# Turning weights and context on the host, and copying two heads' folded weights ahead of Pool's centring

## The chip, the core and the metric

The kernel runs on one core of a Trainium2 chip. The metric is device time in microseconds for one launch; the host's work ahead of the launch is not in it. Engines: PE multiplies (PEld is its weight load), DVE and ACT do elementwise work and empty PSUM, Pool (GpSimd) does small work in SBUF, SP issues all loads and stores on one queue.

## What is computed

Eight layers follow each other, each added to a residual x of 512 tokens by 128 features: cross-attention to a context of 1024 rows by 96 features, then a mixture of experts, four times over in different forms.

```python
x = x + _L0_xattn_ref(_layernorm(x), ctx_768, Wq, Wk, Wv, Wout, bout)   # 8 heads of 128, keys of both batches
x = x + _L0_ffn_ref(_layernorm(x), Wg, bg, We, be)                      # 8 experts, 2 chosen
x = x + _L1_xattn_ref(_layernorm(x), ctx_768, ...)
x = x + _L1_ffn_ref(_layernorm(x), Wg, W1, b1, Wo, bo)                  # 8 experts, 2 chosen
x = x + _L2_xattn_ref(_layernorm(x), ctx_768, ...)                      # ternary weights, 8-bit activations
x = x + _L2_ffn_ref(_layernorm(x), ...)
x = x + _L3_xattn_ref(_layernorm(x), ctx_768, ...)                      # 16 heads of 8
x = x + _L3_ffn_ref(_layernorm(x), ...)
```

Layer 0 is the one that matters most here. For head h, softmax(xn Wq_h (ctx Wk_h)^T) ctx Wv_h Wout_h is added to x.

## The kernel before, in words

Everything is written out by hand: each engine has its own program, and semaphores join them. The order of the work is the order of the calls in the five blocks at the end of `build` (lines 2540 to 2740).

**Folding (layer 0).** For each head the kernel forms A_h = Wq_h Wk_h^T and M_h = Wv_h Wout_h once, so that a head is: query T = A_h^T xn^T (`l0_query_pe`, line 349), scores T^T ctx^T per tile of 128 tokens (`l0_scores_pe`, 342), softmax (maximum on DVE, line 431; exponential on ACT, line 490), turns of the probabilities on PE (`l0_turn_pe`, 353), mixing with the context's rows (`l0_mixed_pe`, 363), and M_h (line 403). PE multiplies two operands whose shared axis lies on the partitions; Wq, Wk, Wv and the context come from memory the other way round. So PE turns them (`fold_turn_pe`, 253; `fold_first_pe`, 261) by multiplying with an identity, into PSUM, and DVE or ACT copies the result back. Head 0's A is made first, heads 1 to 7 in two halves between the first scores (`l0_pe`, 407). M is made inside head 0 (`fold_M_pe`, 287, called at 382), in banks 6 and 7; a wait at 387 keeps the query of head 1, which writes bank 7, behind its copies.

**A_head.** The current head's A lies in one buffer, A_head. ACT fills it for head 0, Pool for the others (`l0_pool`, 531). Pool makes the copy for head 1, then many constants, then the centring of layers 1 and 3, and then, in a loop, the copies for heads 2 to 7; each waits for the query that used the buffer last.

**Centring.** In layers 1 and 3, row 0 of the turned expert weights is subtracted from all the others and a bias is put in its place. Pool does that before the turn, where row 0 is a column (`l1_centre_pool`, 627; `l3_centre_pool`, 859). Both wait for all 16 early loads (5.6 MB to the end of W1). PE turns We before layer 1's norm (`l1_prepare_pe`, 637), W1 before the norms of layers 2 and 3 (`l3_first_w1_pe`, `l3_last_w1_pe`), and ACT copies.

**Other turns.** Layer 4's ternary weights are formed by DVE in gaps of heads 3 to 5 (`l4_early_dve`, 1072), turned by PE in head 5 (`l4_early_pe`, step (5, 0), 1132) and in `l4_ctx_pe` (1235). Layer 6's weights are turned in `l6_prepare_pe` (1816). `warm_pe` (183) issues fillers whose results nobody reads.

**Loads.** All are on SP's queue, in this order with KB: x 256, Wq and Wk of head 0 (64, 48), the context's rows 384, the rest of Wq 448 and Wk 336, Wv 384, Wout 512, bout 64, We 512, ..., W1 2048, then layer 4's. Two bias loads have one descriptor to each element (lines 2556 and 2564).

## Time and profile before

| | |
|---|---|
| median of 3 runs | 536.29 us (535.32 to 536.63) |
| profiled execution | 535.25 us, of which the span from first to last instruction is 533.4 |
| PE busy | 495.5 us, 93% of the span |
| DVE, ACT, Pool busy | 310.7 (58%), 192.4 (36%), 85.7 (16%) |
| chain that ended last | PE 75%, DVE 10%, Pool 5%, SP's queue 4%, ACT 3% |

Times in rows are microseconds from the start of the span. A row of the timeline gives start, duration, engine, line, operation, output and input, how many were merged, and in brackets how long the engine sat idle before and what released it. An fp32 product counts as two matmuls, so the rows show twice the number that the code issues. The end of a matmul is modelled; the distance between two starts is the safer figure.

### The profile page before, as it was taken

Reading aid. Unit: us, or ns where it says so; the run is one execution under the profiler, and the core shown is the slowest. Engines: PE = TensorE matmul, PEld = TensorE weight load, DVE = VectorE, ACT = ScalarE, POOL = GpSimd, SP = SyncE. Lnnn points to the kernel's source line nnn. Section 1 sums busy time; section 2 is a strip of 40 time slices with the busy share of each in tenths; the row PEclk is TensorE's granted clock in tenths of the full one; section 3 lists DMA queues with packets and bytes.
Section 4 is the critical chain, followed back from the end, with each engine's and each line's share of the span. In section 5 each row is a group of like instructions: output and inputs, shape, how many; then the busy total and the mean of one; then the engine's idle time right before and its main releaser. Section 6 shows DMA issues by size and latency. Waiting matters only on the chain.

```text
span 533.4 us, 8022 instructions
## 1 busy us (share of the span) xinstructions
PE 495.5 (93%) x2809; PEld 324.0 (61%) x2827; DVE 310.7 (58%) x786; ACT 192.4 (36%) x376; POOL 85.7 (16%) x193
## 2 busy tenths in 40 slices
PE   7998999999998977999788899999888999989997
PEld 3775676666666446445464565678344555558986
DVE  2734636857665654896857623356757776365442
ACT  3533434534533445444632200211124544333332
POOL 1663000000000230000201282001122222020000
PEclk9999999999999999999999999999979999999999
DMA  8660000000000057000000047553351000003430
GB/s 219 108 180 6 0 0 2 0 1 1 1 1 0 1 158 193 0 1 1 1 0 1 1 165 218 72 66 44 60 110 45 2 0 1 0 2 111 127 120 20
DMA packets 31236, 27.19 MB, mean 51 GB/s; under 512 B 10380, under 2 KB 22420, under 8 KB 31204
## 3 DMA queue, kind: packets, MB, share of 16 engines
q1 hardware_dynamic: 31203, 26.76, 21.0%
q8 instruction: 20, 0.33, 0.2%
q14 instruction: 13, 0.10, 0.1%
HBM read 21.94 MB, written 0.29 MB: 42 GB/s over the span
## 4 chain that ended last, share of the span: by engine, by line
PE 75%; DVE 10%; POOL 5%; SPq 4%; ACT 3%; issue 2%; DMA 2%; DVEq 0%; POOLq 0%; ACTq 0%
PE PS L1541 10%; PE PS L371 9%; PE PS L345 7%; PE PS L1958 6%; PE PS L921 5%; PE PS L359 4%; PE PS L2386 4%; PE PS L1948 3%; PE PS L1933 3%; PE PS L186 2%; PE PS L764 2%; DMA room<-in_L_ffn_W 2%; PE PS L1372 2%; DVE max L2063 2%; POOL room L866 2%
## 5 line engine op out<-in xcount | busy, mean ns | idle before, releaser
L340 ACT ACTIVATE room<-PS 128x512 f32<-128x512 f32 (+7 forms) x122 | 57.9, 496 | 125.6 <-PE PS L1541 29.2
L431 DVE TENSOR_REDUCE row_max<-PS 128x1 f32<-128x1024 f32 x32 | 39.2, 1225 | 40.3 <-PE PS L345 40.3
L345 PE MATMUL PS<-ctxT,room 96*128 96x512 f32 x128 | 60.4, 594 | 0.1
L1541 PE MATMUL PS<-weight_room,room 128*128 128x384 f32 (+1 forms) x256 | 58.5, 383 | 0.9 <-DVE room L1595 0.8
L371 PE MATMUL PS<-room,ctx_rows 128*96 128x256 f32 x256 | 57.9, 379 | 0.8 <-ACT room L340 0.8
L490 ACT ACTIVATE room<-PS,neg_max 128x1024 f32<-128x1024 f32 x32 | 35.7, 1114 | 55.8 <-DVE neg_max L433 55.8
L371 PEld LDWEIGHTS PS<-room,ctx_rows 128*96 128x96 f32 x256 | 41.2, 163 | 16.4 <-issue 3.5
L1541 PEld LDWEIGHTS PS<-weight_room,room 128*128 128x128 f32 x256 | 39.3, 191 | 17.6 <-DVE room L1595 1.7
L2063 DVE TENSOR_REDUCE max<-PS 128x1 f32<-128x512 f32 x64 | 41.1, 686 | 6.9 <-PE PS L1933 6.2
L2146 ACT ACTIVATE room<-PS 128x1024 f32<-128x1024 f32 x32 | 31.0, 1021 | 33.6 <-PE PS L1948 33.4
L186 PE MATMUL PS<-pick,identb 128*128 128x512 bf16 x157 | 40.9, 379 | 0.5
L359 PEld LDWEIGHTS PS<-ident,room 128*128 128x128 f32 x256 | 29.5, 141 | 10.0 <-issue 4.6
L437 DVE COPY room<-PS 128x512 f32<-128x512 f32 x32 | 21.9, 686 | 21.7 <-PE PS L359 21.7
L359 PE MATMUL PS<-ident,room 128*128 128x128 f32 x256 | 33.3, 273 | 0.2 <-ACT room L490 0.2
L345 PEld LDWEIGHTS PS<-ctxT,room 96*128 96x128 f32 x128 | 22.6, 190 | 16.1 <-issue 15.4
L1958 PE MATMUL PS<-room,value_head 128*32 128x256 f32 x256 | 32.0, 394 | 0.0
L921 PE MATMUL PS<-room,xT 128*128 128x512 f32 x64 | 27.7, 593 | 0.0
L1933 PE MATMUL PS<-room 72*128 72x512 bf16 (+1 forms) x64 | 22.5, 397 | 3.4 <-DVE max L2063 2.7
L186 PEld LDWEIGHTS PS<-pick,identb 128*128 128x128 bf16 x168 | 16.5, 101 | 13.6 <-issue 1.1
L180 POOL TENSOR_SCALAR rstd<-moments 128x4 f32<-128x4 f32 (+1 forms) x9 | 2.5, 272 | 134.0 <-DVE moments L162 134.0
L1958 PEld LDWEIGHTS PS<-room,value_head 128*32 128x32 f32 x256 | 13.9, 113 | 14.5 <-issue 5.4
L921 PEld LDWEIGHTS PS<-room,xT 128*128 128x128 f32 x64 | 12.0, 190 | 14.9 <-issue 9.8
(408 smaller groups left out, 757.2 us busy)
## 6 DMA issues: line engine op xcount, KB each, us to landing
weight_room<-in_L_ffn_W SPq DMA_DIRECT2D x24, 256.0 KB, 3.3
room<-comb_dram SPq DMA_DIRECT2D x10, 256.0 KB, 4.9
room<-room SPq DMA_DIRECT2D x9, 256.0 KB
wide<-comb_dram SPq DMA_DIRECT2D x4, 256.0 KB, 6.5
room<-weight_room SPq DMA_DIRECT2D x9, 96.0 KB
room<-comb5T SPq DMA_DIRECT2D x1, 768.0 KB
weight_room<-in_L_xattn_Wout SPq DMA_DIRECT2D x1, 512.0 KB, 8.3
weight_room<-in_L_ffn_We SPq DMA_DIRECT2D x1, 512.0 KB
```

The costliest lines, as they stand in the source:

```text
L186: nc.tensor.matmul(bank(b), identb[:], pick5[:, 0:4, :], start=True, stop=True)
L340: return nc.scalar.activation(dst, src, ACT.Copy)
L345: ins = nc.tensor.matmul(bank(2 * (t % 2) + half), T_head[:, t * P:(t + 1) * P], ctxT[:, half * 512:(half + 1) * 512], start=True, stop=True)
L359: ins = nc.tensor.transpose(bank(4 + half)[:, q * P:(q + 1) * P], probs[:, t % 2, k * P:(k + 1) * P], ident[:])
L371: ins = nc.tensor.matmul(bank(6)[0:C, cols], ctx_rows[:, k, :], probsT[:, k, cols], start=(k == 0), stop=(k == MT - 1))
L431: link(nc.vector.tensor_reduce(row_max[:, t:t + 1], PS[:, 2 * (t % 2):2 * (t % 2) + 2, :], mybir.AxisListType.XY, ALU.max))
L490: nc.scalar.activation(probs[:, t % 2, :].rearrange("p (b k) -> p b k", b=2), PS[:, 2 * (t % 2):2 * (t % 2) + 2, :], ACT.Exp, bias=neg_max ...
L921: nc.tensor.matmul(bank(t), xT[:, t * P:(t + 1) * P], w1T[:, e, :], start=True, stop=True).then_inc(l3_hidden, 1)
L1541: ins = nc.tensor.matmul(bank(2 * half + q)[:, 0:width], scaled[:, n % 2, k * K5 + q * P:k * K5 + (q + 1) * P], w[:, e, :], start=(e == 0) ...
L1933: nc.tensor.matmul(bank(t % 2), query6_stack[0:R6, at(h), t * P:(t + 1) * P], key6_stack[0:R6, at(h), b * KB:(b + 1) * KB], start=True, st ...
L1958: ins = nc.tensor.matmul(bank(7)[rows, 0:K5], value_head[:, side, 4 * b + k, :], probs6[:, side, b, k * K5:(k + 1) * K5], start=(k == 0), ...
L2063: nc.vector.tensor_reduce(max6[:, side, t:t + 1], bank(t % 2), X, ALU.max).then_inc(l6_max, 1)
```

## The change

The host hands over Wq, Wk, Wv (head by head), the context, and the weights of layers 1, 3, 4 and 6 already turned or reordered. The turns on PE and the copies behind them go, with their semaphores. The context is loaded twice: turned (for the scores) and in rows (for the mixing), the rows behind Wout. We, Wg and W1 come with the bias already in row 0, and row 0 itself comes as a second load that is broadcast to all 128 partitions (0.5 MB for We, 2.1 MB for W1); Pool zeroes partition 0 of that and subtracts. Pool copies A_head for heads 2 and 3 ahead of the first and the second centring. Fold M moves from inside head 0 to the place ahead of it. Two runs of fillers are longer (20 in place of 6, 16 in place of 2).

```diff
         def fold_first_pe(pe):
...
             pe.wait_ge(l0_first_loaded, 16 * 2)
-            nc.tensor.transpose(bank(2)[:, 0:P], wq[:, 0:D], ident[:])
-            nc.tensor.transpose(bank(2)[:, P:P + C], wk[:, 0:D], ident[0:C, 0:C]).then_inc(fold_turned, 1)
-            pe.wait_ge(fold_act, 1)
             nc.tensor.matmul(bank(3)[:, 0:C], wqT[:, 0, :], wkT[:, 0, :], start=True, stop=True).then_inc(fold_turned, 1)
-            pe.wait_ge(ctx_loaded, 16)
-            for half in range(2):
-                for q in range(4):
-                    ins = nc.tensor.transpose(bank(half)[0:C, q * P:(q + 1) * P], ctx_rows[:, 4 * half + q, :], ident[:])
-                ins.then_inc(fold_turned, 1)
+            for _ in range(2):
+                nc.tensor.matmul(bank(5), identb[:], identb[:].unsqueeze(1).broadcast_to([P, 4, P]), start=True, stop=True)
...
             l0_scores_pe(pe, 2)
-            if first:
-                fold_M_pe(pe)
             l0_turn_pe(pe, h, 1)
...
             if first:
-                pe.wait_ge(fold_dve, 6)
-                pe.wait_ge(fold_act, 7)
+                pe.wait_ge(fold_dve, 2)
+                pe.wait_ge(fold_act, 2)
...
             pe.wait_ge(l0_qk_loaded, 16 * 2)
-            fold_turn_pe(pe, wq, P, (4, 5))
-            pe.wait_ge(fold_dve, 1)
-            pe.wait_ge(fold_act, 2)
+            fold_A_pe(pe)
+            pe.wait_ge(ctx_loaded, 16)
             pe.wait_ge(l0_T, 1)
             l0_scores_pe(pe, 0)
-            fold_turn_pe(pe, wk, C, (6, 7))
             l0_scores_pe(pe, 1)
-            fold_A_pe(pe)
-            pe.wait_ge(l0_loaded, 16 * 3)
-            fold_turn_pe(pe, wv, C, (6, 7), ((0, 1, 2, 3), (4, 5, 6, 7)))
-            pe.wait_ge(fold_dve, 4)
-            pe.wait_ge(fold_act, 5)
+            pe.wait_ge(l0_loaded, 16 * 4)
+            fold_M_pe(pe)
             l0_head_pe(pe, 0, False)
...
             l7_const_pool(pool, link)
+            l0_A_pool(pool, 2)
             l1_centre_pool(pool, link)
+            l0_A_pool(pool, 3)
             l3_centre_pool(pool, link)
-            with pool.Fori(2, H0) as h:
-                pool.wait_ge(l0_query, h)
-                nc.gpsimd.tensor_copy(A_head[:], A_all[:, bass.ds(h, 1), :].rearrange("p a c -> p (a c)")).then_inc(l0_A, 1)
+            with pool.Fori(4, H0) as h:
+                l0_A_pool(pool, h)
...
             pool.wait_ge(early_loaded, 16 * 16)
-            nc.gpsimd.tensor_copy(we_first[:], we[:, :, 0])
-            link(nc.gpsimd.tensor_tensor(wg1[:], wg1[:], wg1_row[:], ALU.subtract))
-            nc.gpsimd.tensor_copy(wg1[0:1, :], bg1[0:1, :])
-            link(nc.gpsimd.tensor_tensor(we[:], we[:], wide(we_first[:], D), ALU.subtract))
+            nc.gpsimd.memset(we_first[0:1, :], 0.0)
+            link(nc.gpsimd.memset(wg1_row[0:1, :], 0.0))
             nc.gpsimd.tensor_scalar(bq2[:], bq2[:], S2, None, ALU.mult)
-            nc.gpsimd.tensor_copy(we[:, :, 0], be1_cols[:]).then_inc(l1_centred, 1)
...
+            nc.gpsimd.tensor_tensor(wg1[:], wg1[:], wg1_row[:], ALU.subtract)
+            nc.gpsimd.tensor_tensor(weT, weT, we_first, ALU.subtract).then_inc(l1_centred, 1)
...
             l2_value_pe(pe)
-            l3_first_w1_pe(pe)
-            pe.wait_ge(l3_w, 1)
-            warm_pe(0, 6)
+            pe.wait_ge(l1_used, 2)
+            warm_pe(0, 20)
             ln_pe(pe, 2, 0)
             l2_pe(pe)
-            l3_prepare_pe(pe)
-            l3_last_w1_pe(pe)
-            warm_pe(5, 2)
+            warm_pe(5, 16)
+            pe.wait_ge(l3_ones, 2)
             ln_pe(pe, 3, 5)
```

In the same way `l1_prepare_pe`, step (5, 0) of `l4_early_pe`, the last loop of `l4_ctx_pe`, and in `l6_prepare_pe` the four turns with five fillers are gone, with ACT's copies.

PE's rows from the first query to the second tile of head 0. Before (L351 query, L257 turns, L345 scores, L283 fold A, L359 turns of probabilities, L293 fold M):

```order
L351 MATMUL PS<-xT,A_head 96x512
L257 MATMUL PS<-ident,weight_room 128x128 x7
L345 MATMUL PS<-ctxT,room 128x512 x2
L257 MATMUL PS<-ident,weight_room 128x96 x7
L345 MATMUL PS<-ctxT,room 128x512 x2
L283 MATMUL PS<-room 128x96 x7
L257 MATMUL PS<-ident,weight_room 128x96 x8
L359 MATMUL PS<-ident,room 128x128 x8
L345 MATMUL PS<-ctxT,room 128x512 x2
L293 MATMUL PS<-weight_room,room 96x128 x8
L359 MATMUL PS<-ident,room 128x128 x8
```

and now (L305 query, L264 fold A, L299 scores, L272 fold M, L313 turns of probabilities):

```order
L305 MATMUL PS<-xT,A_head 96x512
L264 MATMUL PS<-room 128x96 x7
L299 MATMUL PS<-ctxT,room 128x512 x4
L272 MATMUL PS<-weight_room,room 96x128 x8
L313 MATMUL PS<-ident,room 128x128 x8
L299 MATMUL PS<-ctxT,room 128x512 x2
L313 MATMUL PS<-ident,room 128x128 x8
```

Fold A stands ahead of all scores, fold M ahead of the first head, and the 22 turns are gone.

Pool's rows from the end of the constants to the loop over heads. Before:

```order
L2257 MEMSET onesb 128x128
L630 COPY we_first<-weight_room 128x8
L631 TENSOR_TENSOR wg<-wg,wg_row 128x8
L632 COPY wg<-bg 1x8
L633 TENSOR_TENSOR weight_room<-weight_room,we_first 128x1024
...
L866 TENSOR_TENSOR room<-room,w_first 128x512 x8
L868 COPY room<-b_cols 128x32
...
L545 COPY A_head<-weight_room 128x96
```

and now (L490 is A_head's copy, L570 to L574 the first centring, L782 to L785 the second):

```order
L2080 MEMSET onesb 128x128
L490 COPY A_head<-weight_room 128x96
L570 MEMSET weight_room 1x1024
...
L574 TENSOR_TENSOR weight_room<-weight_room 128x1024
L490 COPY A_head<-weight_room 128x96
L782 MEMSET room 1x4096
L783 TENSOR_TENSOR wg3T<-wg3T,wg_first 128x8
L785 TENSOR_TENSOR room<-room 128x512 x8
```

One copy moved ahead of the wait for the early loads, one between the two centrings.

SP's queue around the context's rows, now:

```order
L2371 DMA room<-in_L_WvT 128x768
L2372 DMA weight_room<-in_L_xattn_Wout 128x8x128
L2373 DMA ctx_rows<-in_ctx 128x2x384
L2374 DMA bout<-in_L_xattn_bout 128x128
L2375 DMA weight_room<-in_L_We_b 128x1024
L2376 DMA weight_room<-in_L_We_first 128x1024
```

The fourth load of the group that fold M waits for, bout, now stands behind one load more.

## Rows read from the trace of the kernel before

**Rows 1.** Chain of waits, 0 to 60 us: start, duration, engine or queue, line.
```profile
4.93 1.42 SPq L2550
...
16.68 3.39 SPq L2565
...
22.25 10.11 DMA room<-in_L_ffn_W
...
36.47 8.00 POOL room L866 x8
...
44.86 0.24 POOL A_head L545
```

**Rows 2.** Timeline, PE's query of head 2.
```profile
45.14 1.10 PE L351 MATMUL PS<-xT,A_head 128*96 128x512 f32 x2 [1.67 <-POOL A_head L545]
```

**Rows 3.** Timeline, PE's first turn of heads 0, 1, 2, 3, 5 and 6.
```profile
17.32 1.07 PE L359 MATMUL PS<-ident,room 128*128 128x128 f32 x8
...
38.12 1.04 PE L359 MATMUL PS<-ident,room 128*128 128x128 f32 x8
...
59.06 1.04 PE L359 MATMUL PS<-ident,room 128*128 128x128 f32 x8
...
78.09 1.04 PE L359 MATMUL PS<-ident,room 128*128 128x128 f32 x8
...
116.38 1.04 PE L359 MATMUL PS<-ident,room 128*128 128x128 f32 x8
...
136.12 1.04 PE L359 MATMUL PS<-ident,room 128*128 128x128 f32 x8
```

**Rows 4.** Timeline, fillers at the start, fillers and first turn before layer 2.
```profile
2.21 3.17 PE L265 MATMUL PS<-identb 128*128 128x512 bf16 x7 [2.21 <-POOL identb L138]
...
191.48 1.24 PE L186 MATMUL PS<-pick,identb 128*128 128x512 bf16 x5
...
194.46 0.33 PE L192 MATMUL PS<-ident,xn 128*128 128x128 f32 x1 [1.74 <-DVE xn L169]
```

**Rows 5.** Timeline, 10 to 17 us: first landing waited for, scores, exponential, fold A.
```profile
10.12 0.75 PEld L257 LDWEIGHTS PS<-ident,weight_room 128*128 128x128 f32 x7 [0.92 <-DMA weight_room<-in_L_xattn_Wk]
...
10.95 1.88 PE L345 MATMUL PS<-ctxT,room 96*128 96x512 f32 x4
...
14.31 1.11 ACT L490 ACTIVATE room<-PS,neg_max 128x1024 f32<-128x1024 f32 x1 [0.38 <-DVE neg_max L433]
...
14.99 1.70 PE L283 MATMUL PS<-room 128*128 128x96 f32 x14
```

**Rows 6.** Timeline, head 0: fold M, turns, scores, ACT's copy of M, next query.
```profile
19.94 1.91 PE L293 MATMUL PS<-weight_room,room 128*96 128x128 f32 x16
...
21.69 1.04 PE L359 MATMUL PS<-ident,room 128*128 128x128 f32 x8
...
22.56 1.88 PE L345 MATMUL PS<-ctxT,room 96*128 96x512 f32 x4
...
22.69 0.58 ACT L340 ACTIVATE weight_room<-PS 96x512 f32<-96x512 f32 x1
...
24.28 1.02 PE L351 MATMUL PS<-xT,A_head 128*96 128x512 f32 x2
```

**Rows 7.** DMA issues: tensor, queue, count, KB, us from issue to landing.
```profile
bout<-in_L_xattn_bout SPq DMA_DIRECT2D x1, 64.0 KB, 8.5
```

**Rows 8.** Busy time by stretch; the last three columns are granted clock, DMA share, GB/s.
```profile
24.00:28.00 4.00, 4.00 (x22) 2.70 (x21) 1.98 (x3) 2.07 (x4) 3.73 (x6) 1.00 0.97 296
316.00:320.00 4.00, 4.00 (x14) 2.41 (x13) 0.79 (x1) 0.00 (x0) 4.00 (x8) 1.00 0.85 284
336.00:340.00 4.00, 4.00 (x17) 2.50 (x16) 1.26 (x3) 0.80 (x3) 0.00 (x0) 1.00 0.54 67
```

**Rows 9.** Timeline, head 5: first turn of ternary weights, and the scores behind them.
```profile
117.25 0.22 PE L1135 MATMUL PS<-identb,td 128*96 128x128 bf16 x1
...
117.91 1.94 PE L345 MATMUL PS<-ctxT,room 96*128 96x512 f32 x4
```

More of the change, by code:

```diff
@@ L251, in build @@
         FOLD_HEADS = ((1, 2, 3), (4, 5, 6, 7))
-        def fold_turn_pe(pe, w, rows, banks, heads=FOLD_HEADS):
-            for half in range(2):
-                for h in heads[half]:
-                    q = h % 4
-                    ins = nc.tensor.transpose(bank(banks[half])[:, q * P:q * P + rows], w[:, h * D:(h + 1) * D],
-                                              ident[0:rows, 0:rows])
-                ins.then_inc(fold_turned, 1)
         def fold_first_pe(pe):
@@ L659, in l1_pe @@
                     pe.wait_ge(l1_comb, 1)
-                nc.tensor.matmul(bank(b), xT[:, t * P:(t + 1) * P], weT[:, 4 * half:4 * half + 4, :],
+                nc.tensor.matmul(bank(b), xT[:, t * P:(t + 1) * P], weT[:, 4 * half * D:(4 * half + 4) * D],
                                  start=True, stop=True).then_inc(l1_y, 1)
@@ L1245, in l4_ctx_pe @@
                 ins.then_inc(l4_ps, 1)
-            b6 = bank(6).bitcast(BF16)
-            for half in range(2):
-                for c in range(4):
-                    ins = nc.tensor.transpose(b6[:, (4 * half + c) * P:(4 * half + c + 1) * P], tf14[:, c, half * P:(half + 1) * P], identb[:])
-            ins.then_inc(l4_w_turned, 1)
         def l4_ctx_act(act):
@@ L2552, in _ @@
-            sp.dma_start(wg1[:], i["L0_ffn_Wg"]).then_inc(early_loaded, 16)
-            sp.dma_start(bg1[:], row(i["L0_ffn_bg"], P)).then_inc(early_loaded, 16)
-            sp.dma_start(wg1_row[:], row(i["L0_ffn_Wg"][0], P)).then_inc(early_loaded, 16)
-            with nc.allow_non_contiguous_dma(reason="1024 elements, one to each row of We"):
-                sp.dma_start(be1_cols[:], i["L0_ffn_be"].rearrange("e o -> o e")).then_inc(early_loaded, 16)
+            sp.dma_start(weT, i["L0_We_b"]).then_inc(early_loaded, 16)
@@ L2740, in _, with laid_out, turned_heads, with_bias @@
             l7_dve(dve)
+def laid_out(np, inputs):
+    out = {name: np.asarray(value) for name, value in inputs.items()}
+    take = out.pop
+    def turned_heads(w):
+        return w.T.reshape(H0_HEADS, D, w.shape[0]).transpose(1, 0, 2).reshape(D, -1)
+    H0_HEADS = 8
+    out["L0_WqT"], out["L0_WkT"], out["L0_WvT"] = (turned_heads(take(f"L0_xattn_W{k}")) for k in "qkv")
+    ctx = out["ctx_768"]
+    out["ctxT"] = ctx.reshape(B, P, KB // P, C).transpose(3, 0, 2, 1).reshape(C, M)
+    def with_bias(w, bias):
+        return np.concatenate([bias.reshape(1, -1), w[1:]], axis=0)
+    we = take("L0_ffn_We").transpose(2, 0, 1).reshape(D, -1)
+    wg = take("L0_ffn_Wg")
+    out["L0_We_b"], out["L0_We_first"] = with_bias(we, take("L0_ffn_be")), we[0]
+    out["L0_Wg_b"], out["L0_Wg_first"] = with_bias(wg, take("L0_ffn_bg")), wg[0]
+    w1 = take("L1_ffn_W1").transpose(2, 0, 1).reshape(D, -1)
+    out["L1_W1_b"], out["L1_W1_first"] = with_bias(w1, take("L1_ffn_b1")), w1[0]
+    wg3 = take("L1_ffn_Wg").T
+    out["L1_WgT"], out["L1_Wg_first"] = wg3, wg3[0]
+    out["L1_WoT"] = take("L1_ffn_Wo").T.reshape(2, P, D).transpose(1, 0, 2).reshape(P, -1)
+    out["L2_Wd2vT"], out["L2_WimgT"], out["L2_WtxtT"] = (take(f"L2_xattn_W_{k}").T for k in ("d2v", "img", "txt"))
+    for l in range(2):
+        w = take(f"L2_xattn_W_att{l}").T
+        out[f"L2_Watt{l}T"] = np.concatenate([w, w], axis=1)
+    out["L2_Wf1T"] = take("L2_xattn_W_f1").T.reshape(2, P, -1).transpose(1, 0, 2).reshape(P, -1)
+    out["L2_Wf2T"] = take("L2_xattn_W_f2").T.reshape(4, P, D).transpose(1, 0, 2).reshape(P, -1)
+    heads, size, first = 16, D // 16, 4
+    q_order = [h * size + j for hs in (range(first), range(first, heads)) for j in range(size) for h in hs]
+    k_order = [2 * h * size + j for j in range(size) for h in range(heads)]
+    v_order = [(2 * h + 1) * size + j for h in range(heads) for j in range(size)]
+    out["L3_WqT"], out["L3_bq"] = take("L3_xattn_Wq")[q_order].T, take("L3_xattn_bq")[q_order]
+    wkv = take("L3_xattn_Wkv")
+    out["L3_WkT"], out["L3_WvT"], out["L3_bk"] = wkv[k_order].T, wkv[v_order].T, out["L3_xattn_bkv"][k_order]
+    out["L3_WoT"] = take("L3_xattn_Wo").T
+    return out
 def kernel(**inputs):
@@ L2749 @@
     arrays, given = {}, {}
[L2750 removed]
+    for name, value in laid_out(np, inputs).items():
         a = np.ascontiguousarray(value)
```

275 lines of the change are left out of this document (66 added, 209 removed).

## The prediction

> **What bounds the kernel now.** I read the page first (PE is busy 93% of the span, so time goes where PE waits or does work that another place could do), then the chain of waits, then the timeline of the first 140 us, where most of the edits lie.
>
> The chain of the first 45 us does not run through PE. It runs through SP's load queue, the landing of the layer-3 weights, Pool's centring of them, Pool's copy of a head's folded weights, and only then PE [rows 1]. The reader is to see that a small copy, A_head for head 2, stands in Pool's queue behind 12 us of centring, which itself waits for a load that lands at 22.25 + 10.11 = 32.36 us. PE pays for it at 45.14: its query for head 2 waits 1.67 us [rows 2].
>
> The timeline of PE gives the length of each head of layer 0, from one head's first turn to the next [rows 3]. An undisturbed head takes 78.09 - 59.06 = 19.03 us with PE gapless, so there PE is the bound. Three heads are longer: head 0 (38.12 - 17.32 = 20.80), head 1 (20.94) and head 5 (136.12 - 116.38 = 19.74). What removes PE work or a PE wait inside layer 0 comes back one for one; that is where the change can earn. Heads 2 to 7 apart from 5 hold nothing that it removes.
>
> Between layers PE is not the bound: the layer norm runs DVE, Pool, DVE, and PE waits for the normalized rows, 1.74 us in one such place [rows 4].
>
> **The change part by part.**
>
> *Start of the program.* The turns of wq and wk for head 0 go, with two ACT copies, and the turns of the context. Nothing is gained by that alone: PE next needs the other heads' weights, and these land at 10.12 [rows 5], after the query of head 0. The same bytes stand ahead of that landing in the new queue (256 + 64 + 48 + 384 + 448 + 336 KB), so I keep 10.1. From there the old order was turns of wq, scores, turns of wk, scores, fold A, turns of wv, and the first head at 17.32. The new order is fold A, scores twice, fold M, first head. Fold A took 14.99 to the next group at about 16.5, so 1.53 [rows 5]. One pair of scores took 24.28 - 22.56 = 1.72 [rows 6]. Fold M took 21.69 - 19.94 = 1.75 [rows 6]. So 10.1 + 1.5 + 3.4 + 1.75 = 16.8 against 17.32: **-0.5**. The softmax of tile 0 does not stand in the way: before, its exponential ended 15.42, which is 2.6 us after the end of its scores at 12.83 [rows 5]; now the scores end about 13.4, so 16.0.
>
> Fold M also waits for four loads instead of three: the context's rows (384 KB) were moved behind wout, ahead of bout. Before, bout landed 8.5 us after its issue at 4.93 [rows 1, 7], so 13.4. With 0.39 MB more ahead of it, at the 284 to 296 GB/s that loads reach here [rows 8], it lands at about 14.8. Fold M would be ready to start at 15.1. So the load is just covered, with 0.3 us to spare; each us later costs one. I take 0, and keep +2 us as the bad end (the rate of the start may be half of that).
>
> *Head 0.* It loses fold M, 1.75 us, but a wait moves in. The query of head 1 writes bank 7, which ACT must first have emptied of fold M. That copy ends at 22.69 + 0.58 = 23.27, 5.95 us after the head's start [rows 6]; it stands behind the exponential of tile 2 on ACT and does not get earlier. PE, without fold M, arrives after 24.28 - 17.32 - 1.75 = 5.21 us. So 0.74 us of the 1.75 turn into a wait: **-1.0**. Behind the waiting query stand the turns of tiles 2 and 3, so nothing is pulled ahead of it.
>
> *Head 1.* Pool copies A_head for head 2 ahead of the first centring. The copy stands then behind constants that Pool has finished before 32.36 in any case (it was waiting for the load by then [rows 1]), and behind the query of head 1; PE needs it at about 42 (head 1 then starts at 16.8 + 19.9 = 36.7, and its query comes 5.2 later). So the wait goes whole: 20.94 - 19.03 = **-1.9**. Late next would be head 3's copy. It stands behind the first centring only, which ends 36.47 - 32.36 = 4.1 us after the loads land; PE needs it one head later, at 36.7 + 19.0 + 5.2 = 61. The second centring (8.00 us) follows it and is due at layer 3.
>
> *Head 5.* Nine turns of the ternary weights go: 117.91 - 117.25 = **-0.7** [rows 9]. Six ACT copies go too; ACT waited there, so they are worth nothing. DVE's ternary passes keep their widths.
>
> *Between the layers.* The turns of We, W1, Wg, Wo, Wf1 and layer 6's weights go from PE, and their copies from ACT. All lie in the shadow of a layer norm, where PE waits for DVE [rows 4]: worth 0. If that cover were gone they would be worth their length, about 2 us for W1's first sixteen. Two places get fillers instead, 20 and 16. At 0.25 us each [rows 4] the 20 take at most 5 us and may end just as the normalized rows come; each that came later would cost 0.25.
>
> There PE's clock has to be thought of. In the trace PE sat idle 1.74 us ahead of such a layer norm, and the granted clock stayed 1.00, that is 2.4 GHz, in every stretch I asked [rows 4, 8]. Head 0's start shows the other level, 1.2 GHz: seven fillers took 3.17 us there, 0.45 each, against 0.25 each later [rows 4]; such a spell costs 1.4 us where PE is the bound. The Trainium skill (TensorE: Matmul & The Clock Gate, section on HAM oscillation) says that PE's clock falls to half when PE is left idle for long, and it thereby speaks against taking work from PE without fillers, as this change does ahead of layers 1 and 5. By the row these gaps cost 0, by the rule 1.4 us each; the trace has shown no fall at gaps of 1.7 us, so I take 0 and give the rule a rival.
>
> *Loads.* Removed are the element-wise loads of two biases, whose like holds up the queue for 3.39 us at the load behind it [rows 1]. Added are broadcasts of We's and W1's first rows, 0.5 and 2.1 MB, and the context twice: 3.0 MB on top of 5.6. At 296 GB/s [rows 8] that is 10 us, so the early loads land at 33 to 43 instead of 32.36. Nothing needs them before 57 (61 less Pool's 4.1): 0.
>
> Sum: -0.5 - 1.0 - 1.9 - 0.7 = **-4.1 us**. The profiled execution took 535.25 (span 533.4 and 1.85 around it), so 531.2. The median of the runs shown, 536.29, lies 1.04 above it, so 532.2 on that footing. I forecast **532.0**.
>
> **The rivals.**
>
> *A late or slow start (smaller gain).* Either the loads before fold M are late by 1 to 2 us, or PE falls to the lower level once in the thinner start or in one of the bare gaps. For it: only 0.3 us of spare, and less work on PE between 5.5 and 10 us. Against it: equal bytes, and the gaps above. Price +1.4 to +2: 533.4 to 534.2. With both spells of the rule it is 534.8.
>
> *PE gains nothing, because the wait only moves (no change).* Head 0's wait grows past 0.74 and head 1 finds another late copy. For it: ACT and DVE run in a fixed order beside PE. Against it: heads 2 and 3 keep the same order without a gap [rows 3]. It gives about 535.5.
>
> *The broadcasts are slow (slower).* Place: Pool's wait for all sixteen early loads, ahead of head 3's A_head. Loads of another shape move at only 67 GB/s [rows 8]; if the 3.0 MB did too, they would take 45 us, land at 77, and head 3's query would wait 77 + 4.1 - 61 = 20 us, less the 4.1 gained: 551. It begins to cost at a landing past 57, and the kernel is slower by over 0.3% past 63, that is under 100 GB/s. Against it: broadcasts of rows in the middle of the kernel ran at 284 GB/s [rows 8].
>
> *A larger gain.* The weights land earlier in their new shape (128 even rows in place of 96), or a copy taken from ACT was on the path after all: another 1 to 2 us, 530.5.
>
> **How the numbers follow.** Two measurements of this kernel can be told apart beyond about 0.3%, 1.6 us. The forecast has a chance of 0.67, the larger gain 0.08, the smaller gain 0.13 (most of it still beyond 0.3%), no change 0.08, slower 0.04. So faster 0.86, same 0.10, slower 0.04. The range reaches from 530.2 (the larger gain) to 534.8 (the smaller gain with both spells), which also takes in the 1 us between the profiled run and the median.
>
> **What would show it.** Right: the first head starts near 16.8; fold A begins with the landing near 10.1; a wait of 0.7 us for an ACT copy ahead of head 1's query; no wait for A_head; every head from 1 to 6 near 19.0 (head 4 and 6 a little more, for their own small products); the layer norms as long as now. Wrong: a wait for bout or the context's rows ahead of fold M, fillers or scores at the spacing of 0.45, a wait of PE for Pool at head 3, or a gain that comes after 175 us.

## The result, and the profile after

The changed kernel took **529.81 us** (median of five runs, 529.63 to 532.65) beside 535.36 us for the kernel before (five runs, 534.91 to 536.63): ratio 0.9889, 95% interval 0.9861 to 0.9917. Forecast were 532.0 us, range 530.2 to 534.8. The kernel is faster as forecast; the time lies 0.4 us below the range. Two later measurements of the same kernel gave medians of 532.28 us (eight runs, ratio 0.9924, 0.9899 to 0.9950) and 532.76 us (twelve runs, 0.9930, 0.9895 to 0.9966). Taken together, nine of its 25 runs lie between 529.5 and 529.9 (the lower group), and the other 16 between 531.3 and 537.4 (the upper group). What parts them is the first thing to find.

The profiled execution is the one of 532.65 us (span 530.9), 3 us longer than the other four of its measurement. PE is busy for 493.4 us (495.5 before), ACT for 180.9 (192.4 before), Pool for 90.2 (85.7).

Timeline of PE in the changed kernel: start, duration, line, and in brackets the wait ahead of it. First the start of the program, then head 1's query, then the first turns of heads 1, 2, 3, 5 and 6.

```profile
2.20 3.17 PE L254 MATMUL PS<-identb 128*128 128x512 bf16 x7 [2.20 <-POOL identb L138]
6.13 0.74 PE L256 MATMUL PS<-room 128*128 128x96 f32 x2 [0.76 <-DMA room<-in_L_WkT]
6.67 1.06 PE L258 MATMUL PS<-identb 128*128 128x512 bf16 x2
7.52 1.06 PE L192 MATMUL PS<-ident,xn 128*128 128x128 f32 x4
9.27 2.02 PE L305 MATMUL PS<-xT,A_head 128*96 128x512 f32 x2 [0.69 <-ACT xT L202]
11.08 3.04 PE L264 MATMUL PS<-room 128*128 128x96 f32 x14
13.96 3.63 PE L299 MATMUL PS<-ctxT,room 96*128 96x512 f32 x8
17.42 1.91 PE L272 MATMUL PS<-weight_room,room 128*96 128x128 f32 x16
19.17 1.04 PE L313 MATMUL PS<-ident,room 128*128 128x128 f32 x8
...
25.19 1.07 PE L305 MATMUL PS<-xT,A_head 128*96 128x512 f32 x2 [0.67 <-issue]
...
39.08 1.04 PE L313 MATMUL PS<-ident,room 128*128 128x128 f32 x8
...
58.12 1.04 PE L313 MATMUL PS<-ident,room 128*128 128x128 f32 x8
...
77.15 1.04 PE L313 MATMUL PS<-ident,room 128*128 128x128 f32 x8
...
115.44 1.04 PE L313 MATMUL PS<-ident,room 128*128 128x128 f32 x8
...
134.47 1.04 PE L313 MATMUL PS<-ident,room 128*128 128x128 f32 x8
```

Read beside [rows 3]: heads 0, 1 and 5 are 19.91, 19.04 and 19.03 us long, against 20.80, 20.94 and 19.74. That is 3.5 us of the forecast's 3.6. But the first head starts at 19.17, not at 16.8. The products of the start are as long as at half of PE's speed: the query takes 2.02 us, where head 1's takes 1.07, and fold A 3.04 us where it took 1.70 [rows 5]. From the scores at 13.96 on they are at full speed.

A second place differs. Busy time of PE by stretch in the kernel before: length, busy time and instructions, granted clock, DMA share, GB/s.

```profile
390.00:395.00 5.00, 4.19 (x22) 0.63 0.46 53
395.00:400.00 5.00, 4.87 (x28) 0.68 0.66 193
400.00:405.00 5.00, 4.16 (x32) 1.00 0.37 125
```

The same view of the changed kernel:

```profile
395.00:400.00 5.00, 4.29 (x33) 1.00 0.66 200
400.00:405.00 5.00, 3.69 (x18) 0.80 0.34 115
405.00:410.00 5.00, 5.00 (x35) 0.86 0.02 3
```

Each kernel has one stretch below the full clock in layer 6, at another place and of another length. The rest agrees. Lengths in us, from the timelines, each from the first row of turns that is named (the two columns to the right are experiments, told below; the fillers at the start alone, and those at the start, ahead of layer 5's norm and in layer 6):

| stretch | before | changed, profiled | with start fillers | with all fillers |
|---|---|---|---|---|
| start to first head | 17.32 | 19.17 | 16.40 | 16.59 |
| head 0 / 1 / 5 | 20.80 / 20.94 / 19.74 | 19.91 / 19.04 / 19.03 | 19.92 / 19.03 / 19.03 | 19.91 / 19.03 / 19.03 |
| norm of layer 1 to norm of layer 4 | 75.76 | 75.68 | 75.81 | 75.68 |
| norm of layer 4 to norm of layer 5 | 45.70 | 45.72 | 45.71 | 45.70 |
| norm of layer 5 to norm of layer 6 | 69.71 | 69.89 | 69.88 | 69.87 |
| second row of layer 6's norm turns to norm of layer 7 | 91.68 | 90.75 | 90.60 | 89.16 |
| norm of layer 7 to PE's end | 60.96 | 60.96 | 60.96 | 60.96 |

### The profile page after: what moved, and what is told of

It is laid out like the page before. It is cut to its first block, busy times and chain, and to the rows that moved or that the text cites. A ratio compares the mean times of both kernels' runs of the same rounds, so it can differ in the third digit from the quotient of the medians.

```text
span 530.9 us, 7848 instructions
## 1 busy us (share of the span) xinstructions
PE 493.4 (93%) x2756; PEld 319.3 (60%) x2756; DVE 308.8 (58%) x782; ACT 180.9 (34%) x346; POOL 90.2 (17%) x190
## 4 chain that ended last, share of the span: by engine, by line
PE 80%; DVE 8%; DMA 3%; ACT 3%; POOL 2%; issue 2%; SPq 1%; DVEq 0%; ACTq 0%
PE PS L325 10%; PE PS L299 10%; PE PS L1388 10%; PE PS L313 5%; PE PS L1781 5%; PE PS L803 5%; PE PS L2209 4%; PE PS L1771 2%; PE PS L186 2%; PE PS L1756 2%; DMA room<-weight_room 2%; PE PS L690 2%; PE PS L1219 2%; PE PS L305 2%; PE PS L2221 1%
## 5 line engine op out<-in xcount | busy, mean ns | idle before, releaser
L294 ACT ACTIVATE room<-PS 128x512 f32<-128x512 f32 (+7 forms) x109 | 51.6, 491 | 118.0 <-PE PS L1388 29.2
L299 PE MATMUL PS<-ctxT,room 96*128 96x512 f32 x128 | 60.2, 593 | 0.0
L186 PE MATMUL PS<-pick,identb 128*128 128x512 bf16 x191 | 48.1, 379 | 0.0
L313 PEld LDWEIGHTS PS<-ident,room 128*128 128x128 f32 x256 | 29.5, 141 | 10.4 <-ACT room L433 5.0
L313 PE MATMUL PS<-ident,room 128*128 128x128 f32 x256 | 33.3, 273 | 0.2 <-ACT room L433 0.2
L299 PEld LDWEIGHTS PS<-ctxT,room 96*128 96x128 f32 x128 | 22.7, 190 | 16.6 <-issue 15.9
L186 PEld LDWEIGHTS PS<-pick,identb 128*128 128x128 bf16 x191 | 18.7, 100 | 16.6 <-issue 1.1
L202 ACT ACTIVATE xT<-PS 128x512 f32<-128x512 f32 (+1 forms) x9 | 4.9, 549 | 52.5 <-PE PS L192 52.5
L1781 PEld LDWEIGHTS PS<-room,value_head 128*32 128x32 f32 x256 | 13.6, 111 | 14.1 <-issue 4.5
## 6 DMA issues: line engine op xcount, KB each, us to landing
room<-in_L_W_b SPq DMA_DIRECT2D x1, 2048.0 KB, 10.1
```

What stands on the lines that cost most here:

```text
L186: nc.tensor.matmul(bank(b), identb[:], pick5[:, 0:4, :], start=True, stop=True)
L294: return nc.scalar.activation(dst, src, ACT.Copy)
L299: ins = nc.tensor.matmul(bank(2 * (t % 2) + half), T_head[:, t * P:(t + 1) * P], ctxT[:, half * 512:(half + 1) * 512], start=True, stop=True)
L313: ins = nc.tensor.transpose(bank(4 + half)[:, q * P:(q + 1) * P], probs[:, t % 2, k * P:(k + 1) * P], ident[:])
L1781: ins = nc.tensor.matmul(bank(7)[rows, 0:K5], value_head[:, side, 4 * b + k, :], probs6[:, side, b, k * K5:(k + 1) * K5], start=(k == 0), ...
```

## The experiments

Each kernel ran beside the kernel before, and its ratio and interval are against those runs. "Spell" means a stretch in which PE's products take up to twice their usual time. A run's mean granted clock is the share of PE's full clock (2.4 GHz) that was on record over the whole run.

### The start

**The changed kernel again, twice.** No edit.

> The changed kernel once more, to see how its executions differ. Theory A (the start's spell): in the profiled execution PE's first products ran at half speed until 14 us (query 2.02 us in place of 1.10, fold A 3.04 in place of 1.70), which cost some 2.3 us; an execution near 529.8 has its first head at 16.8 to 17.3 in place of 19.17, and the length of the rest is the same. Theory B (layer 6): the executions differ between 380 and 465 us, where the changed kernel's profile has one half-speed spell at 402 to 408 us; the first head then starts at 19.2 in each. Median 529.8 by both; a profile near 532.6 shows the late head, one near 529.8 tells A from B.

> The changed kernel a third time. If the profiled execution is one near 529.7, its first head starts at 16.3 to 16.6 with the query 1.1 us and fold A 1.7 us long, in place of 17.9 to 21.3. If it is one of 532 or more, the first head is late again, or there is a half-speed stretch at the norm of layer 5 or in layer 4. If a profile at 529.7 shows a late first head, the start is not what parts the two groups.

Measured: 532.28 and 532.76 us, as above. Both profiles are of executions of the upper group, 532.81 and 532.90 us. In the first the head starts at 17.89 and a longer spell in layer 6 adds to it; here the clock of the start is on record (busy time by stretch):

```profile
8.00:12.00 4.00, 3.45 (x11) 0.59 1.08 341
```

In the first profile of the changed kernel the same stretch has 1.00, with products of twice the length in it. In the second repeat the head starts at 19.25 us and all else is as in the first profile:

```profile
9.18 2.02 PE L305 MATMUL PS<-xT,A_head 128*96 128x512 f32 x2 [0.69 <-ACT xT L202]
11.00 3.14 PE L264 MATMUL PS<-room 128*128 128x96 f32 x14
...
19.25 1.04 PE L313 MATMUL PS<-ident,room 128*128 128x128 f32 x8
```

No profile caught an execution near 529.7, so the test that would have shown its start directly did not happen. The mean granted clock of each run settles it in part. All nine runs of the lower group have 0.997, as has the profile after, whose one spell on record is layer 6's. The runs of 532.58, 532.65 and 532.90 us have 0.997 too, and two of them are the profiles whose slow start is not on that record: some 3 us more, with nothing more on record. The other 13 runs have 0.980 to 0.993, so they have further spells, at the start (as the execution of 532.81 us) or elsewhere. The next kernel shows the start from the other side.

**More fillers at the start.**

```diff
-            for _ in range(7):
+            for _ in range(9):
                 nc.tensor.matmul(bank(5), identb[:], ...)
...
             ln_pe(pe, 0)
+            for _ in range(2):
+                nc.tensor.matmul(bank(5), identb[:], ...)
             l0_pe(pe)
```

> The changed kernel with nine fillers in place of seven ahead of the first product and two more between the first turns and the first query, so that PE stands still for less than 0.3 us at a time before 9.3 us. Theory A (the start's spell at half speed is due to PE's pauses of 0.76, 0.5 and 0.69 us there): the query takes 1.1 us and fold A 1.7 in every execution, first head at 16.8 to 17.3, all five executions near 529.8 and none near 532.6. Rival: the rise of the clock comes at its own time, whatever PE does there; then one execution in some is still 2 to 3 us longer, and the median stays at 529.8 or rises by the fillers' own 0.5 us.

Measured: 529.92 us (ratio 0.9909, 0.9874 to 0.9944); four of five runs at 529.84 to 530.21, one at 534.52. Timeline of PE:

```profile
7.87 0.59 PE L2464 MATMUL PS<-identb 128*128 128x512 bf16 x2
8.72 1.10 PE L305 MATMUL PS<-xT,A_head 128*96 128x512 f32 x2 [0.26 <-ACT xT L202]
9.65 1.70 PE L264 MATMUL PS<-room 128*128 128x96 f32 x14
11.19 3.62 PE L299 MATMUL PS<-ctxT,room 96*128 96x512 f32 x8
14.65 1.91 PE L272 MATMUL PS<-weight_room,room 128*96 128x128 f32 x16
16.40 1.04 PE L313 MATMUL PS<-ident,room 128*128 128x128 f32 x8
```

Four fillers in PE's pauses bring the query to 1.10 us and fold A to 1.70, and the first head to 16.40, 2.8 us earlier than in the profile after; the other rows of the table hardly move, and the time is that of the lower group. So a start at full speed is enough for 529.8, and one at half speed for 532.7. That the lower group has the one is the reading that fits, but it is not on a profile; in the upper group the start is one cause among several.

A slow start is not the changed kernel's alone, and goes with the landing of the first load. The start of the kernel before, as profiled:

```profile
5.50 0.37 PE L267 MATMUL PS<-ident,weight_room 128*128 128x128 f32 x1
...
6.76 1.04 PE L274 MATMUL PS<-ident,ctx_rows 128*96 128x128 f32 x8
```

The same rows of the kernel before with fillers in layer 6 (told below):

```profile
6.42 0.47 PE L267 MATMUL PS<-ident,weight_room 128*128 128x128 f32 x1 [1.04 <-DMA weight_room<-in_L_xattn_Wk]
...
8.09 1.92 PE L274 MATMUL PS<-ident,ctx_rows 128*96 128x128 f32 x8
```

Nine profiles are of kernels without the added fillers at the start, five with the new layout and four with the old. In six of them PE pauses 0.54 to 1.04 us behind its seven fillers, until the first load has landed, and the products behind are slow. In the other three it goes on within 0.28 us, and they are quick at first; one of the three, the first repeat, then pauses 0.74 us ahead of the norm's turns and is slow behind that. In the eight profiles with the added fillers no pause behind the first of them is over 0.50 us, and all eight starts are quick.

### Pool's order

**The order alone, in the kernel before**, and **the same with layer 6's fillers** (which are told below).

```diff
+            l0_A_pool(pool, 2)
             l1_centre_pool(pool, link)
+            l0_A_pool(pool, 3)
             l3_centre_pool(pool, link)
-            with pool.Fori(2, H0) as h:
+            with pool.Fori(4, H0) as h:
```

> The kernel before, with Pool's order alone changed: A_head of heads 2 and 3 copied ahead of the two centrings. My theory: head 1 is 19.03 us long in place of 20.94, head 0 stays at 20.80, and the time falls by 1.9 us, to 533.4 against 535.4. Rival: the wait moves on to head 2 or 3 (head 3's copy stands behind a centring that starts at 32.4 and lasts 4.1 us, so it is there at 36.5 and is needed at 64), then the gain is under 1 us, 534.5 to 535.4.

> The kernel before with fillers in layer 6 and with Pool's order changed, and nothing else. Head 1 is 19.03 us long, and the lowest times fall by 1.9 us from 532.3 to 530.4, the median from 533.4 to 531.5. Rival: the gain is lost later in layer 0: 532.3.

Measured: 535.43 us (ratio 0.9990, 0.9964 to 1.0016), and 533.78 us (ratio 0.9957, 0.9925 to 0.9988) against 533.38 us of the kernel with layer 6's fillers alone. Both medians miss what was expected, 533.4 and 531.5 us: as times, next to nothing (the lowest times of the second pair are 1.2 us apart, 531.06 and 532.25). The timeline of the first says otherwise; queries of heads 1 and 2:

```profile
24.48 1.02 PE L351 MATMUL PS<-xT,A_head 128*96 128x512 f32 x2
...
43.51 1.02 PE L351 MATMUL PS<-xT,A_head 128*96 128x512 f32 x2
```

19.03 us lie between them, against 20.86 before, and no wait: the step does what the forecast said. The profiles show two things that can hide it in the time. Both profiled executions have a spell in layer 4 (48.35 and 47.14 us from norm to norm in place of 45.70); why it came with this order is open. And a late start is paid for by the wait that is removed. The kernel with layer 6's fillers alone was profiled with a late start, first head 19.86 in place of 17.32; Timeline, its queries of heads 1 and 2:

```profile
26.82 1.02 PE L351 MATMUL PS<-xT,A_head 128*96 128x512 f32 x2
...
46.13 1.10 PE L351 MATMUL PS<-xT,A_head 128*96 128x512 f32 x2
```

Its start is 2.54 us late, but the query of head 2 only 46.13 - 45.14 = 0.99 us [rows 2], since A_head comes at its own time. Without Pool's wait a late start counts in full: with both edits the first head starts at 19.75 us, and 19.03 us lie between the two queries again. So the order is worth 1.8 us behind a quick start and 0.3 us (19.31 against 19.03) behind a late one.

**The copies put back behind the centrings, in the changed kernel**, and **the same with all fillers**.

```diff
-            l0_A_pool(pool, 2)
             l1_centre_pool(pool, link)
-            l0_A_pool(pool, 3)
             l3_centre_pool(pool, link)
-            with pool.Fori(4, H0) as h:
+            with pool.Fori(2, H0) as h:
```

> The changed kernel with Pool's copies for heads 2 and 3 put back behind both centrings. By the changed kernel's trace the early loads land at 29.5, the first centring ends at 33.5, and the second, which stands at 45.57 to 59.16 there, is 13.6 us long in the new layout (8.0 before); put back, it ends at about 47.2, and PE, which wants A_head for head 2 at 43 to 44.3, waits 3 to 4.5 us for it: the new layout alone would make the old order dearer than the 1.67 us it cost before. Head 1 is 22 to 23.5 us long in place of 19.1 and the time is 3 to 4.5 us above the changed kernel's. Rival: the loads land so much earlier that the order costs no more than before: 1.9 us or less.

> The changed kernel with all fillers, and Pool's copies for heads 2 and 3 put back behind both centrings. Without a late start PE wants A_head for head 2 at 41.7 and gets it at 47.6, as in the run without fillers: a wait of 6 us, so 534.3 against 528.3, that is slower than the kernel before with fillers in layer 6 (533.4). If the 545 and 547 of the run without fillers came from the wait itself (PE's clock falls in a pause of 6 us) and not from other spells, the time is higher still and the trace shows half speed behind the wait. Rival: the landing of the loads shifts with PE's earlier start and the wait is under 3 us: 531.

Measured: 542.65 us (four runs, 539.57 to 547.48, ratio 1.0146, 1.0082 to 1.0210), and 540.67 us (twelve runs, 538.34 to 541.77, ratio 1.0069, 1.0043 to 1.0096) against 528.41 with all fillers. Timeline of Pool in the first of them, the second centring and the copy for head 2:

```profile
33.79 3.50 POOL L780 MEMSET room<- 1x4096 f32 x1
...
37.53 9.87 POOL L783 TENSOR_TENSOR room<-room 128x512 f32<-128x512 f32 x8
...
47.34 0.28 POOL L488 COPY A_head<-weight_room 128x96 f32 x1
```

Timeline of PE in the second, the query of head 2:

```profile
48.84 2.02 PE L305 MATMUL PS<-xT,A_head 128*96 128x512 f32 x2 [7.25 <-POOL A_head L488]
```

In the first, A_head came at 47.6 us (expected: 47.2), but PE waited 1.09 us and not the 3 to 4.5 expected, since its start was 2.1 us later still than in the profile after; most of what that kernel loses lies in spells. In the second PE was early and waited 7.25 us, and behind that wait its products ran at half speed (query 2.02 us). By the norm of layer 1 that kernel is 182.34 - 173.66 = 8.7 us behind its twin, and 4.2 us more go in a spell in layer 4. Why that spell stood in the profiled execution was not settled. So the two halves of the change belong together: the new layout makes the centring of layer 3 13.6 us long, 3.5 us to clear one partition and 9.9 us to subtract (the subtractions took 8.00 before [rows 1]), and without the new order it makes the kernel slower.

### ACT's copy of M

**The copy ahead of the exponential of tile 1**, in the changed kernel, and **the same with the start's fillers**.

```diff
             l0_exp_act(act, 0, 0)
+            fold_M_copy(act, act_copy, 1, fold_act)
             l0_exp_act(act, 0, 1)
...
-                if t == 0 and isinstance(h, int) and h == 0:
-                    fold_M_copy(act, act_copy, 1, fold_act)
```

> The changed kernel, with ACT's copy of the second half of M moved ahead of the exponential of tile 1. If the 0.67 us wait of PE ahead of head 1's query is made by that copy's place on ACT, the wait goes, head 0 is 19.2 to 19.3 us long in place of 19.91, and the time falls by 0.6 us, to 529.2. Rival: the exponential of tile 1 gets late by the copy's 0.6 us and the turn of tile 1 waits for it in place of the query: no change, 529.8.

> The changed kernel with the start's four more fillers and ACT's copy of M ahead of the exponential of tile 1, both together. If the two act on different things, their gains add: first head at 16.4, query of head 1 5.2 us behind it in place of 6.0, lowest times 0.75 us below the 529.85 of the fillers alone, so 529.1. Rival: they do not add (the copy of M holds up the exponential of tile 1 once the start is quick): 529.8.

Measured: 531.27 us (530.72 to 534.67, ratio 0.9918, 0.9891 to 0.9944) and 532.36 us (528.81 to 536.08, ratio 0.9930, 0.9898 to 0.9961). Timeline of PE with the first edit alone. From the first head's start to the query of head 1, 24.10 - 18.91 = 5.19 us pass in place of 6.02, and the wait is gone:

```profile
18.91 1.04 PE L313 MATMUL PS<-ident,room 128*128 128x128 f32 x8
...
24.10 1.02 PE L305 MATMUL PS<-xT,A_head 128*96 128x512 f32 x2
```

So the 0.67 us that the profile puts down to "issue" was the place of ACT's copy. Behind the query the rest of head 0 is 0.08 us longer; 0.75 us remain. The medians do not show them: 532.36 us with both edits is 2.4 us more than the 529.92 with the fillers alone. Nine of those ten runs have a mean granted clock of 0.980 to 0.990, where four of the five with the fillers alone have 0.997, so they have a further spell; the profiled one has it in layer 4 (48.33 us). Why it comes so often with this edit is open. The lowest time with both edits, 528.81, is 1.0 us under that of the fillers alone, and with all fillers the copy is worth 0.7 us (lowest times 527.42 against 528.13).

### The pauses ahead of the norms

**The 20 and 16 fillers taken out**, with the start's fillers in.

```diff
             pe.wait_ge(l1_used, 2)
-            warm_pe(0, 20)
             ln_pe(pe, 2, 0)
             l2_pe(pe)
-            warm_pe(5, 16)
             pe.wait_ge(l3_ones, 2)
```

> The changed kernel with the start's four more fillers, and without the 20 and 16 fillers that the change puts ahead of the norms of layers 2 and 3. My theory: these norms bound the time through DVE and Pool, and a pause of PE there costs nothing: 529.9, the layers as long as now (16.55 and 19.1 us from norm to norm). Rival: PE's clock falls to half in the bare pauses, and the products behind each norm run at half speed for a while: 1.4 us each, 531.3 to 532.7, to be seen as products of twice the length behind 190 and 209 us.

Measured: 536.96 us (twelve runs, all above 535.4), 7 us over the 529.92 with them, and as slow as the kernel before (ratio 1.0018, 0.9990 to 1.0047). Timeline of PE at layer 2's norm:

```profile
189.88 0.45 PE L192 MATMUL PS<-ident,xn 128*128 128x128 f32 x1 [4.74 <-DVE xn L169]
190.12 0.63 PE L186 MATMUL PS<-pick,identb 128*128 128x512 bf16 x1
190.55 0.42 PE L192 MATMUL PS<-ident,xn 128*128 128x128 f32 x1
```

After a pause of 4.74 us a filler takes 0.63 us where it takes 0.38. Both norms together lose 2.2 us. The profiled execution, of 538.18 us, has the rest in further spells: 1.3 us in layer 4, 1.4 at layer 5's norm, 1.5 in layer 6, 1.1 in layer 7. Why there were more of these, too, is open. My theory was wrong here: these fillers, counted as at most harmless, carry more than the work that the change saves.

**Eight fillers ahead of layer 5's norm**, on top of the start's fillers, the early copy of M, and fillers in layer 6.

```diff
+            warm_pe(3, 8)
             ln_pe(pe, 5, 3)
```

> The kernel of the layer 6 fillers with eight fillers more, ahead of layer 5's norm, where the change took PE's turns away and left a pause of 1.80 us (before, PE had no pause there). Theory C: this bare pause lets PE's clock fall, and the products behind it run at half speed in about half of the executions (the stretch from that norm's first turn to the next norm's is 71.25 us in place of 69.88 in four of the eight profiles of changed kernels so far, and in neither of the two of kernels with the old turns). Then the stretch is 69.9 here, and the executions near 530.1 go, or the lowest falls from 528.6 by up to 1.4. Rival: the fall comes at its own time whatever stands ahead of the norm; then the spread stays as it is, or eight fillers delay the norm by some 0.2 us.

Measured: 528.00 us (527.42 to 530.37, ratio 0.9830, 0.9789 to 0.9870), against 528.81 without them; the lowest falls by 1.2 us. Two of the six runs stay at 529.95 and 530.37, against what was expected; the profile, of the first of them, has a spell in layer 4 (48.34 us). Timeline of PE at this norm, without the eight:

```profile
291.36 1.05 PE L1668 MATMUL PS<-wv6T,ctxT 96*128 96x128 f32 x8
294.20 0.33 PE L192 MATMUL PS<-ident,xn 128*128 128x128 f32 x1 [1.79 <-DVE xn L169]
...
296.12 1.48 PE L186 MATMUL PS<-pick,identb 128*128 128x512 bf16 x3
```

The same place with them:

```profile
294.66 1.89 PE L186 MATMUL PS<-pick,identb 128*128 128x512 bf16 x8
296.62 0.33 PE L192 MATMUL PS<-ident,xn 128*128 128x128 f32 x1
...
297.76 0.81 PE L186 MATMUL PS<-pick,identb 128*128 128x512 bf16 x3
```

The same pause was in nine profiles of kernels with the change; in four the fillers behind it took 1.48 us or about that in place of 0.81 and the stretch to the next norm 71.23 to 71.25 us in place of 69.88. With the eight fillers it is 69.87 to 69.89 in all four profiles. The four kernels with the old turns there, whose PE has no pause at this place, show no slow norm. Four of nine against none of four would be little by itself; the runs add to it. Without the eight fillers none of six has a mean granted clock above 0.996, with them three of six have 0.999 or 1.000.

### Layer 6, and the change in work alone

**Fillers in PE's pauses at the start of layer 6's heads**, in the changed kernel with the start's fillers and the early copy of M, in the kernel before, and in the changed kernel with the other fillers but without the early copy.

```diff
+            warm_pe(5, 4)
             l6_st_pe(pe, 0, 0, first=True)
...
             for t in range(T):
+                if t == 2:
+                    warm_pe(7, 3)
                 l6_row_scores_pe(pe, 2, t)
             l6_early_head_pe(pe, 1, False)
+            l6_warm_pe(3)
             pe.wait_ge(l6_q_stack, 16 * 9)
...
                 for t in range(T):
+                    l6_warm_pe(1 if t else 6)
                     l6_row_scores_pe(pe, h + 3, t)
```

> As the kernel with the start's fillers and the early copy of M, with fillers put into PE's pauses at the start of layer 6's heads (1.11, 0.81, 0.3 to 0.5, and 0.81 with three of 0.2 us), where each profile so far shows one half-speed spell, at 390 or at 402 us. If the pauses bring the spell, it goes, and the stretch from layer 6's second norm turn to layer 7's norm is 89.5 to 90 us in place of 90.6 to 92.3; lowest times 0.6 to 1 us below the kernel without them, and less spread. Rival: the spell comes anyway (it is not the pauses), then nothing changes or the fillers cost some 0.3 us.

> The kernel before, with the same fillers in layer 6's pauses, as the footing for the next kernel. The stretch from layer 6's second norm to layer 7's norm falls from 91.7 us to 89.1, and the time from a median of 536.0 to 533.5 to 534.5. If the spell in layer 6 comes for a cause of the changed kernel's, nothing happens here: 536.0.

> The changed kernel with the fillers at the start, ahead of layer 5's norm and in layer 6, but ACT's copy of M at its place: what the change is worth in work alone, once the half-speed spells are taken from both sides. My sum says 4.1 us below the kernel before with fillers in layer 6; the traces of layer 0 say 4.4. So 528.0 to 528.8, and 0.75 above the kernel with the early copy of M. If the gain over the forecast were more work saved somewhere, it would be 5.3 to 5.6 us below.

Measured: 528.81 us (528.58 to 530.13, ratio 0.9865, 0.9827 to 0.9903); the kernel before 533.38 us (532.25 to 534.48, ratio 0.9935, 0.9909 to 0.9961); the changed kernel with all fillers 528.41 us (528.13 to 530.59, ratio 0.9844, 0.9804 to 0.9884). The stretch in layer 6 is 88.8 to 89.2 us in all seven profiles with these fillers and 90.6 to 92.4 in all ten without, old layout or new. So that spell belongs to the pauses, and to both kernels. The lowest time of the first of the three fell by 0.2 us only, for 0.6 to 1 expected; its profile has the slow norm of layer 5.

The last two answer what the change is worth in work. Their medians are 5.0 us apart, their lowest times 532.25 - 528.13 = 4.1 us. The first has two groups, 532.25 to 532.93 and 533.83 to 534.48, six runs each; its profile (534.08) has the late start. Four of the second's six runs lie at 528.13 to 528.44. If the lower group of the first is the one with a quick start, which no profile caught, the work is 4.1 us, the sum of the forecast, and not 5.3 to 5.6. That it agrees to a tenth is partly luck: the start gives more than was summed, and layer 6 with its fillers is 0.3 us longer in the changed kernel (89.16 against 88.83).

**Fillers in layer 4 as well**, on top of the kernel with eight fillers ahead of layer 5's norm: three more ahead of layer 4's norm, two and three ahead of its first products.

```diff
-            warm_pe(7, 4)
+            warm_pe(7, 7)
             ln_pe(pe, 4)
...
             pe.wait_ge(l4_feat, 6)
+            warm_pe(3, 2)
             whole_max_pe(pe, 3)
...
                 if l == 0:
+                    warm_pe(3, 3)
                     pe.wait_ge(l4_feat, 7)
```

> As the kernel with fillers ahead of layer 5's norm, and with eight more in PE's pauses from layer 4's norm to its first scores (0.78, 0.48, 0.87 us), where two of ten profiles show a half-speed spell of 2.6 us. If the pauses bring it, the lowest time stays and the executions 2 to 3 us above it go: all within 0.5 us. Rival: the added fillers come late at the norm and cost 0.3 to 0.6 us.

Measured: **527.40 us**, six runs within 527.30 to 527.54 (ratio 0.9814, 0.9777 to 0.9852). Busy time of PE by stretch: the granted clock is 1.00 throughout.

```profile
0.00:260.00 260.00, 249.09 (x1131) 1.00 0.19 57
260.00:372.00 112.00, 104.71 (x553) 1.00 0.33 71
372.00:465.00 93.00, 87.87 (x631) 1.00 0.14 27
465.00:525.00 60.00, 54.75 (x485) 1.00 0.27 84
```

This version beats both kernels, and its runs spread over 0.24 us, where those of the kernel before spread over 7.

## Why the prediction was right, and where it was not

*Heads 0, 1 and 5* (-1.0, -1.9, -0.7): right to 0.1 us each. The wait that moved into head 0 was 0.67 us for 0.74, and it was ACT's copy, as the early copy showed. No wait for A_head at heads 2 or 3. *Between the layers* (0): 75.76 against 75.68 us from layer 1's norm to layer 4's.

*The start* (-0.5): the chain of steps was right, and at full speed it is quicker than the sum: the first head at 16.3 to 16.6 us for 16.8 in all eight profiles with the fillers, since fold A started at 9.65 and not with a landing at 10.1. Neither bout nor the context's rows were waited for. The sum took it that every product there takes its usual time. In all five profiles without the added fillers it does not, and the first head starts at 17.9 to 21.3. That is the rival "a late or slow start", which I priced at 1.4 us and gave 0.13; against 16.5 it costs 1.4 to 2.8 us in four of the five.

*Loads*: taken to land at 33 to 43 us, they landed at 29.5, and the queue moved 426 GB/s at 20 to 24 us where I had used 296. Nothing hung on it in the new order. In the old one much would have: I did not price what the new layout does to the centring of layer 3 (subtractions of 9.9 us for 8.0, and 3.5 us of clearing).

*The clock*: "the granted clock stayed 1.00, that is 2.4 GHz, in every stretch I asked", and "the trace has shown no fall at gaps of 1.7 us, so I take 0". This is the step that failed, and in both directions. The stretches that I asked [rows 8] left out the one where the trace of the kernel before does show the lower level: 0.63 and 0.68 between 390 and 400 us, in layer 6. The sum has no term for it, yet its length differs with the change: the stretch is 91.68 us before and 90.60 to 90.75 in four profiles with the change. That made the time shorter than forecast. At the bare pauses it went the other way. Ahead of layer 1 the 0 held. Ahead of layer 5, where the pause is 1.80 us, the fall came in four of nine profiles and cost 1.4 us. That is the price that I had given the rule of the Trainium skill (TensorE: Matmul & The Clock Gate, section on HAM oscillation), of a PE left idle for long, and left out of the sum. The trace agrees with the rule where the 20 and 16 fillers were taken away (a pause of 4.74 us); the fall behind 1.80 us is more than it says. One trace without a fall is no proof that a pause is free.

*Why 529.81 lies below the range, then.* The profile with the start's fillers is of an execution of 529.86 us, as long as those of the lower group, and the profile of before is of one of 535.25. The table splits the 5.3 us between their spans: 0.9 at the start (for 0.5), 3.5 in heads 0, 1 and 5 (for 3.6), 1.1 in layer 6 (for 0), less 0.2 between the layers (for 0). So the mechanism in layer 0 was right; what the sum lacked is layer 6's spell, put at nothing, and 0.4 us of the start. The rest is the footing: I set the forecast on the median of three runs, 536.29, and the median beside the changed kernel was 535.36. I had taken measurements of this kernel to agree within 0.3%; 91 runs of it reach from 534.1 to 541.7.

The shorter spell is not luck alone. Twelve of the 25 runs of the changed kernel have a mean granted clock of 0.997, as its profiles with the shorter spell have; of the 86 runs of the kernel before with a clock on record five reach 0.996. But four of the eight profiles with the new layout and no fillers in layer 6 show a longer one (92.2 to 92.4 us). Why it is shorter more often now was not tested.

The 25 runs together have a median of 532.5 and the 91 of the kernel before 536.2, 3.7 us apart. That the forecast of 532.0 lies close to this is luck: spells that I did not price add to some runs what layer 6 takes from others. A range of honest width would have let both groups in.

## What to carry to other kernels

Where PE bounds the time, a change that takes work off PE or moves it also opens pauses, and a pause can cost more than the work that was saved: count the pauses ahead of PE-bound stretches, put fillers in them, and look for products of twice their usual length behind each. Ask of a copy that moves up in a queue what the rest of the change does to the work it overtakes; here, behind a quick start, the new order was worth 1.8 us in the old layout and 8.7 us in the new one (one profile of each). Where runs of one kernel differ by more than the edit, compare lengths of the same stretch in the traces, and take the spells out of both sides before the times are compared.

## What the runs showed of the hardware

PE's record of the granted clock is not complete at the start of a program: in the profile after, 8 to 12 us has 1.00 and products of twice the length; in its first repeat the same stretch has 0.59. The length of a known product is the better clock. And pauses far below the 4.74 us one were followed by a fall: 1.80 us ahead of layer 5 in four of nine profiles, and in the profile after a row of 0.81, 0.21, 0.26 and 0.21 us in layer 6, at 400 to 403 us (0.80 between 400 and 405), where fillers ended it.
